# A graph layer on one core: TensorE's signals as drains, eight chunk sums in PSUM in two passes, feed-forward groups rewritten

## The edit

Where TensorE raised a semaphore on a matmul in the sort, in the placement and in the passes, it now does so with a `drain` behind it, less often. In the passes one signal covers four chunks (two in pass 2). Passes 3 and 4 multiply 256 columns in place of 257 (the last column counts edges, and the counts of passes 1 and 2 are kept in `inv`), and have eight places in PSUM, two in a bank. The sort columns that ride along in pass 1 are multiplied behind each group of four, from rings of 16 in place of 8. In the leaky step ScalarE makes both halves and VectorE merges them with one operation. In the feed-forward groups the transposes read the sums themselves, the mean is applied behind the second weights, one normalization is left in place of two (its variance is adjusted), ScalarE scales it, and gamma and beta are folded into the experts' first weights and biases and the router's during pass 4, so GpSimd's two operations go. TensorE's groups are unrolled, skip and residual rows have two buffers.

```diff
-    AB = 4
-    GP = 2
-    RING = 8
+    RING = (8, 16)
+    def width(p):
+        return FC if p < 2 else F
+    def banked(p):
+        return 4 if p < 2 else 8
+    def group(p):
+        return 2 if p == 1 else 4
-    LEAD = 6
+    LEAD = 8
...
+        def chunk_sum(p, k):
+            j = k % banked(p)
+            return PS[:, 4 + j, 0:FC] if p < 2 else PS[:, 4 + j // 2, (j % 2) * F:(j % 2 + 1) * F]
...
             def add_chunk(p, i, k, block_of):
-                if k % GP == 0:
-                    dve.wait_ge(s_mm[p], i * (U // GP) + (k // GP + 1))
+                if k % group(p) == 0:
+                    dve.wait_ge(s_mm[p], i * (U // group(p)) + (k // group(p) + 1))
                 dve.wait_ge(s_acc[p], i * U + (U + k))
-                a = accs[p % 2][:, ds(block_of[k], 1), :].rearrange("p a f -> p (a f)")
-                TT(a, a, PS[:, 4 + k % AB, 0:FC], ALU.add).then_inc(s_acc[p], 1)
+                a = accs[p % 2][:, ds(block_of[k], 1), 0:width(p)].rearrange("p a f -> p (a f)")
+                TT(a, a, chunk_sum(p, k), ALU.add).then_inc(s_acc[p], 1)
...
             for n in range(NR7):                       # ScalarE, leaky step
                 act.wait_ge(s_hz, n + 1)
-                A(positive[n % 2], accs[1][:, n * R7:(n + 1) * R7, 0:F], ACT.Relu).then_inc(s_hr, 1)
+                if n >= 2:
+                    act.wait_ge(s_fin, NR7 + n - 1)
+                a = accs[1][:, n * R7:(n + 1) * R7, 0:F]
+                A(negative[n % 2], a, ACT.Relu, scale=-1.0)
+                A(a, a, ACT.Relu).then_inc(s_hr, 1)
...
-            def scale_shift(q, par, n):                # GpSimd, feed-forward
-                pool.wait_ge(s_xh, q + 1)
-                v = xh[par][:, 0:n, :]
-                link(gp.tensor_tensor(v, v, fr["gb"][:, 0, :].unsqueeze(1).broadcast_to([P, n, F]), ALU.mult))
-                gp.tensor_tensor(v, v, fr["gb"][:, 1, :].unsqueeze(1).broadcast_to([P, n, F]), ALU.add).then_inc(s_xf, 1)
...
             def dve_second(q, par, n):                 # VectorE, feed-forward
-                link(TT(x2, fo["skip"][:, 0:n, :], PS[:, 2 + 2 * par:4 + 2 * par, :].rearrange("p a (b f) -> p (a b) f", f=F)[:, 0:n, :], ALU.add))
-                link(TS(low, x2, 0.0, a_col[:, 0:1], ALU.min, ALU.mult))
-                link(STT(out=x2, in0=x2, scalar=0.0, in1=fo["resid"][:, 0:n, :], op0=ALU.max, op1=ALU.add))
-                link(TT(x2, x2, low, ALU.add))
-                link(norm(lambda j: accs[1][:, ds(q * G + j, 1), 0:F].rearrange("p a f -> p (a f)"), lambda j: low[:, j, :], s_v1, s_d1, q, n))
-                norm(lambda j: low[:, j, :], lambda j: low[:, j, :], s_v2, s_d2, q, n).then_inc(s_xh, 1)
+                for j in range(n):
+                    m = STT(out=accs[1][:, ds(q * G + j, 1), 0:F].rearrange("p a f -> p (a f)"),
+                            in0=PS[:, 2 + 2 * par + j // 2, (j % 2) * F:(j % 2 + 1) * F], scalar=inv[:, 1, ds(q * G + j, 1)],
+                            in1=skips[par][:, j, :], op0=ALU.mult, op1=ALU.add)
+                m.then_inc(s_z, 1)
+                dve.wait_ge(s_d1, q * 2 + 1)
+                link(STT(out=x2, in0=x2, scalar=0.0, in1=resids[par][:, 0:n, :], op0=ALU.max, op1=ALU.add))
+                link(STT(out=x2, in0=low, scalar=sm["nega"], in1=x2, op0=ALU.mult, op1=ALU.add))
...
+                TS(rstd[:, 0, 0:n], mv[:, 0:n, 1], 1.0 + EPS, EPS * EPS, ALU.mult, ALU.add).then_inc(s_v1, 1)
...
             def histogram(o):                          # TensorE
...
-                    m.then_inc(s_hist, 1)
+                    if b % 2 or b == NB - 1:
+                        signal(s_hist)
...
             def rank(o, b):
...
-                    m = MM(bank, row_of[:, b, :], ln["carry"][:, h * HE:(h + 1) * HE], start=False, stop=True)
-                m.then_inc(s_rank, 1)
+                    MM(bank, row_of[:, b, :], ln["carry"][:, h * HE:(h + 1) * HE], start=False, stop=True)
...
             for b in range(NB):
                 rank(0, b)
+                signal(s_rank)
...
-            def product_pass(p, start, end, body=None):
+            def product_pass(p, start, end, body=None, columns=False):
...
-                        if k % GP == 0:
-                            pe.wait_ge(s_acc[p], i * U + (U + k + GP - AB))
-                        m = MM(PS[:, 4 + k % AB, 0:FC], ohg[:, k, :], gbuf[:, k, :], start=True, stop=True)
-                        if k % GP == GP - 1:
-                            m.then_inc(s_mm[p], 1)
+                        if k % group(p) == 0:
+                            pe.wait_ge(s_acc[p], i * U + (U + k + group(p) - banked(p)))
+                        MM(chunk_sum(p, k), ohg[:, k, :], gbuf[:, k, 0:width(p)], start=True, stop=True)
                         if body is not None:
                             body(i, k)
+                        if k % group(p) == group(p) - 1:
+                            signal(s_mm[p])
+                            if columns:
+                                for c in range(k + 1 - group(p), k + 1):
+                                    sort_column(1, i, c)
...
-            product_pass(3, 0, TURNS)
+            def fold_body(i, k):
+                if k == 4:
+                    pe.wait_ge(s_shift, i - FOLD + 3)
+                    for kt in range(KT):
+                        m = MM(PS[:, 0, :], fa_["shift"][:, kt, :], fr["w1"][:, ds(i - FOLD, 1), kt, :].rearrange("p a h -> p (a h)"),
+                               start=kt == 0, stop=kt == KT - 1)
+                    signal(s_fold)
+            product_pass(3, 0, FOLD)
...
+            product_pass(3, FOLD, FOLD + NE, fold_body)
+            product_pass(3, FOLD + NE, TURNS)
```

More of the change, by code:

```diff
@@ L92, in gps_layer @@
     G = 4
+    FOLD = 16
     ER = 4
@@ L182, in gps_layer @@
             "edges": ((2, EC), i32), "key16": ((EC,), f16), "pos": ((EC,), f32), "chunk0": ((EC,), f32),
[L183 to L186, removed]
+            "slot0": ((EC,), f32), "fa0": ((EC,), f32), "fb0": ((EC,), f32)})
+        ring0 = carve(gbuf_flat, {"ohc": ((RING[0], NC), f16), "ohs": ((RING[0], P), f16)})
+        ring1 = carve(region, {"ohc": ((RING[1], NC), f16), "ohs": ((RING[1], P), f16), "ti": ((2, EC), i32),
+                               "ohv": ((2 * RING[1], P), f16), "unp": ((NC,), i32)})
+        at_ohv = RING[1] * (NC + P) // 2 + 2 * EC
+        r["row_of"] = region[:, at_ohv:at_ohv + NB * P // 2].bitcast(f16).rearrange("p (b n) -> p b n", n=P)
+        for name in ("ti", "ohv", "unp"):
+            r[name] = ring1[name]
         ohc, ohs = [ring0["ohc"], ring1["ohc"]], [ring0["ohs"], ring1["ohs"]]
@@ L264, in gps_layer @@
         s_used = sem("s_used")
-        s_stat, s_sd, s_ln, s_xn, s_xt, s_xtc, s_t1, s_t1c, s_lnd, s_lnfree, s_xpad = [
-            sem(n) for n in ("s_stat", "s_sd", "s_ln", "s_xn", "s_xt", "s_xtc", "s_t1", "s_t1c", "s_lnd", "s_lnfree", "s_xpad")]
+        s_stat, s_sd, s_ln, s_xn, s_xtc, s_t1c, s_lnd, s_lnfree, s_xpad = [
+            sem(n) for n in ("s_stat", "s_sd", "s_ln", "s_xn", "s_xtc", "s_t1c", "s_lnd", "s_lnfree", "s_xpad")]
         s_g = [sem(f"s_g{k}") for k in range(U)]
@@ L280, in gps_layer @@
         s_fw = sem("s_fw")
-        (s_fl, s_gr, s_gt, s_gtc, s_u, s_v1, s_d1, s_v2, s_d2, s_xh, s_xf, s_xfd, s_xfree, s_xft, s_xftc, s_lg, s_lgc,
+        (s_gt, s_gtc, s_u, s_z, s_v1, s_d1, s_fold, s_shift, s_xf, s_xfd, s_xfree, s_xft, s_xftc, s_lg, s_lgc,
          s_ei, s_ed, s_ex, s_ecnt, s_etot, s_eoh, s_eohv, s_eused, s_eopen, s_esort, s_iw, s_ready,
          s_it, s_t1e, s_c1, s_up, s_b1, s_ge, s_t2, s_c2, s_dn, s_b2, s_scl, s_yfreed, s_add, s_od) = [sem(n) for n in (
-             "s_fl s_gr s_gt s_gtc s_u s_v1 s_d1 s_v2 s_d2 s_xh s_xf s_xfd s_xfree s_xft s_xftc s_lg s_lgc "
+             "s_gt s_gtc s_u s_z s_v1 s_d1 s_fold s_shift s_xf s_xfd s_xfree s_xft s_xftc s_lg s_lgc "
              "s_ei s_ed s_ex s_ecnt s_etot s_eoh s_eohv s_eused s_eopen s_esort s_iw s_ready "
              "s_it s_t1e s_c1 s_up s_b1 s_ge s_t2 s_c2 s_dn s_b2 s_scl s_yfreed s_add s_od").split()]
+        s_fl = [sem(f"s_fl{n}") for n in range(2)]
         s_ys = [sem(f"s_ys{k}") for k in range(ER)]
@@ L425, in load @@
             def load(q, par, n):
-                if not (isinstance(q, int) and q == 0):
-                    sp.wait_ge(s_v1, q)
+                if not (isinstance(q, int) and q < 2):
+                    sp.wait_ge(s_v1, q * 2 - 3)
                     settle(sp)
-                sp.dma_start(fo["skip"][:, 0:n, :], rows(skip_d, q * G, n)).then_inc(s_fl, 16)
-                sp.dma_start(fo["resid"][:, 0:n, :], rows(resid_d, q * G, n)).then_inc(s_fl, 16)
+                sp.dma_start(skips[par][:, 0:n, :], rows(skip_d, q * G, n)).then_inc(s_fl[par], 16)
+                sp.dma_start(resids[par][:, 0:n, :], rows(resid_d, q * G, n)).then_inc(s_fl[par], 16)
             def store(q, par, n):
@@ L440, in _ @@
             sp.wait_ge(s_fin, 3 * NR7 + 1)
-            load(0, 0, G)
```

(154 more changed lines are left out.)

51 lines of the change are left out of this document (25 added, 26 removed).

## What the kernel has to compute

```python
def _hconv(x, W, b, src, dst, n):              # used twice: W1, b1 and W2, b2
    xt = x @ W
    m = segment_sum(xt[src], dst, n) * Binv[:, None]
    out = segment_sum(m[dst], src, n) * Dinv[:, None]
    return out + b

def gnn(x):                                    # _prelu: x where x >= 0, else a * x
    h = _prelu(_hconv(x, W1, b1, src, dst, n), a)
    return _prelu(_hconv(h, W2, b2, src, dst, n) + x, a)

xn = _layernorm(x)
x = x + gnn(xn) + mix(xn)
# feed-forward, on y = _layernorm(x): it normalizes once more, routes, and runs two experts a row
yn = normalize(y) * gamma + beta
logits = yn @ Wr + br                          # top 2 of 8, softmax
x = x + sum_e w[e] * (gelu(yn @ W1[e] + b1[e]) @ W2[e] + b2[e])
```

## Baseline

| What | Value |
|---|---|
| Time, median of 3 runs | 8476.2 us (8424.28 to 8482.17) |
| The profiled execution: its own time, its span | 8530.96 us, 8529.2 us |
| Mean granted TensorE clock (1 is full) | 0.747 |
| TensorE: matmul busy, weight load busy | 4671.5 us (55%), 2899.7 us (34%) |
| VectorE busy | 3779.6 us (44%) |
| GpSimd busy | 4106.3 us (48%) |
| ScalarE busy | 1384.7 us (16%) |
| Adds of chunk sums (VectorE), first and last start | 1150.7 us, 7554.8 us |

### One profiled run, no edit

The page is one execution under the profiler, slowest core; times in us unless marked ns, Lnnn a source line. Parts: engine busy times, 40 slices in busy tenths (PEclk is TensorE's granted clock), DMA queues, the critical chain, the costliest instruction groups (busy, mean ns, idle before and its releaser), DMA issues. The chain is left out here.

```text
span 8529.2 us, 93336 instructions
## 1 busy us (share of the span) xinstructions
PE 4671.5 (55%) x16858; PEld 2899.7 (34%) x16859; DVE 3779.6 (44%) x11251; ACT 1384.7 (16%) x4213; POOL 4106.3 (48%) x4256
## 2 busy tenths in 40 slices
PE   3116966666666655565543454445344444454796
PEld 1004533333333323343332233333223222334564
DVE  5105754444444444454445444444433333467323
ACT  0004843333333300000000000000000000000242
POOL 3761034444444455565554566565555655532342
PEclk7558988888888867787776677777666666666898
DMA  2002012222222242232223333333532222231114
GB/s 85 0 17 76 0 42 58 58 58 58 58 58 58 58 108 79 80 88 81 81 76 77 102 110 109 109 108 107 135 106 82 84 82 82 82 73 51 33 62 130
DMA packets 330997, 639.22 MB, mean 75 GB/s; under 512 B 81808, under 2 KB 201444, under 8 KB 330448
## 3 DMA queue, kind: packets, MB, share of 16 engines
q0 software_dynamic: 191808, 490.67, 21.4%
q1 hardware_dynamic: 131396, 140.16, 5.0%
q10 hardware_dynamic: 7756, 7.97, 0.3%
HBM read 551.49 MB, written 87.01 MB: 75 GB/s over the span
## 5 line engine op out<-in xcount | busy, mean ns | idle before, releaser
L525 POOL DMA_INDIRECT gbuf<-table,idxb x3520 | 3355.9, 953 | 3010.9 <-ACT idxb L650 1440.7
L1342 PE MATMUL PS<-gbuf,ohg 128*128 128x257 f32 x7040 | 2528.3, 490 | 2904.4 <-DVE acc L940 1563.9
L1342 PEld LDWEIGHTS PS<-gbuf,ohg 128*128 128x128 f32 x7040 | 1558.6, 240 | 3798.9 <-DVE acc L940 1992.5
L940 DVE TENSOR_TENSOR acc<-acc,PS 128x257 f32 x3520 | 1496.0, 425 | 2988.5 <-remote 1430.8
L949 DVE TENSOR_SCALAR ohg<-iota,dl 128x128 f32<-128x128 f16 x2664 | 795.5, 305 | 497.4 <-issue 474.5
L1311 PE MATMUL PS<-region 128*128 128x440 f16 x3328 | 842.8, 380 | 0.0
L650 ACT COPY idxb<-idx 128x4 int32 (+1 forms) x884 | 168.0, 190 | 3701.9 <-DVE acc L940 2754.3
L640 ACT ACTIVATE region<-region,acc 128x128 f16<-128x128 f16 x838 | 336.4, 401 | 1292.1 <-DVE region L891 1109.5
L1311 PEld LDWEIGHTS PS<-region 128*128 128x128 f16 x3328 | 352.2, 106 | 329.5 <-issue 88.7
L534 POOL DMA_INDIRECT scattered_d<-acc x384 | 369.6, 963 | 142.0 <-issue 123.4
L890 DVE TENSOR_SCALAR region<-iota_c,acc 128x880 f16<-128x880 f16 x838 | 393.3, 469 | 53.0 <-issue 53.0
(11 more groups left out here) (282 smaller groups left out, 3804.6 us busy)
## 6 DMA issues: line engine op xcount, KB each, us to landing
gbuf<-table,idxb POOLq DMA_INDIRECT x3520
table<-acc SPq DMA_DIRECT2D x21, 896.0 KB, 6.7
region<-xt_d SPq DMA_DIRECT2D x98, 128.0 KB
gbuf<-ye_d SPq DMA_DIRECT2D x12, 1024.0 KB, 7.5
xpad_d<-acc SPq DMA_DIRECT2D x1, 6272.0 KB, 21.9
xn_d<-acc SPq DMA_DIRECT2D x49, 128.0 KB
xt_d<-acc SPq DMA_DIRECT2D x49, 128.0 KB
table<-acc SPq DMA_DIRECT2D x49, 128.0 KB
```

The lines of the kernel that those rows point to most:

```text
L525: gp.indirect_dma_start(gbuf[:, k, 0:F], None, tables[p], bass.IndirectOffsetOnAxis(idxb[:, k:k + 1], 0)).then_inc(s_g[k], 16)
L940: TT(a, a, PS[:, 4 + k % AB, 0:FC], ALU.add).then_inc(s_acc[p], 1)
L1342: m = MM(PS[:, 4 + k % AB, 0:FC], ohg[:, k, :], gbuf[:, k, :], start=True, stop=True)
```

## A guess before measuring

The prediction took a ring of waits between engines, not one engine's busy time, to bound the four passes. Its savings, less perhaps 20 us for folding gamma and beta, summed to about 1065 us off 8476: 7410 us, range 6950 to 7900.

## Timing with the edit

The kernel now needs 1.2% more time.

The changed kernel takes 8576.65 us (median of 10 runs) against 8471.78 us before (10 runs, measured beside it): ratio 1.0124, 95% interval 1.0106 to 1.0143. It is 1.2% slower. One of its ten runs, 9497.59 us at a granted clock of 0.58, fell into a slower state and is left out of the ratio. Its profiled run took 8577.8 us, with a span of 8575.8 us. The profiled run of before (8530.96 us) lies 59 us above its own median, so the two traces show only 47 us of the difference of 105 us.

What follows compares the result with a forecast made beforehand.

Steps and rivals of the forecast that it cites:

- The step that failed: VectorE's adds: 1430.8 us of "remote" waits, about 6 us in each of 220 turns, read as late matmul signals that drains would remove.
- Passes 3 and 4: Last two passes, eight chunks in PSUM: a turn falls from 25.4 to about 21.5 us, 430 us over 110 turns.
- Pass 2: Second pass, keeping pairs and four places in PSUM: about 3 us saved in 55 turns, 165 us.
- Pass 1: First pass, 34 us a turn, groups of four in only four places: 4 us saved in 52 turns, 200 us.
- The feared 40 us a turn: Pass 1 in the case for a slowdown: TensorE and VectorE alternate, at 40 us a turn against 34 us.
- the other side: Rival: late matmuls, not signals; drains empty the array every four chunks; ends near 8650 us; slower by over 1%: chance 0.04.
- The steps before the passes: Steps ahead of pass 1, said to have the same late signals: about 150 us saved.
- The feed-forward part: Feed-forward groups: second normalization (4.9 us) and two GpSimd steps go, steps merged; 9 us in 12 groups, 110 us.
- The leaky step: Leaky step, made by ScalarE and merged by VectorE: some 30 us saved.

## Looking back

### Why the prediction was wrong

**The step that failed.** The prediction read 1430.8 us of "remote" waits as matmul signals that arrive late, and let drains bring most of that back. In fact TensorE itself was late. Its matmuls are held up in the stretches in which GpSimd issues indirect DMAs, and a drain waits for held matmuls just as their own increments do. The delay goes with the number of matmuls ahead of the signal: 10.4 us for four of them in a counting step and 21.8 us for eight in a pass, where they take 1.0 and 2.0 us with no indirect DMA beside them. With drains VectorE's add waits 2600.7 us for them; with the drains taken out again and all else changed, 1630.9 us for "remote". With pass 4's gathers replaced by direct loads of as many bytes (from consecutive rows, so other rows are added), the pass fell from 1399 to 596 us and no drain was late; with unrelated indirect DMAs added to that, each group of four chunks was held for 18 us. The change touches no indirect DMA, so it could not take the hold away.

**The main cause of the slowdown** is the drains, with the places where they stand. They cost 1.6%: with increments on the matmuls again the kernel is at 0.9965 of the time before (0.9937 to 0.9992), with drains at 1.0124. A drain empties the array, and the next matmuls start behind it: in the sort of the first direction, where no indirect DMA runs, TensorE is idle for 36 of 386 us with drains and for 2 of 332 without, 54 us in all. By one execution of either, drains also cost 54 us in pass 2, 40 us in pass 4 and 29 us in placing, and give 63 us back in pass 1. Of these only pass 1's is well clear of what a stage varies by, and why drains help there is open; in pass 2 the drains also stand behind the matmuls that ride along, where the increments stood ahead of them.

**Passes 3 and 4** were to gain 430 us, with a turn near GpSimd's 20 us. By the traces they stayed as they were (-4 and +11 us, the fold of gamma and beta included, where pass 3 alone varies by 20 us between executions). GpSimd's rate was not the next bound: the hold comes from the gathers themselves, so more places in PSUM do not help while they run. With direct loads in place of the gathers they were worth only about 10 us in pass 4 (605 us for the kernel before, 596 for the changed one).

**Pass 2** was to gain 165 us and gained nothing: it took 1581 us, where the kernel before took 1511 us in its profile and 1574 us in another execution. With the drains undone it took 1527 us. How much of the 70 us is the change's is open.

**Pass 1** was to gain 200 us and gained 44. The feared 40 us a turn did not come: over the 52 turns with the sort it is 34.8 us, against 35.9 before. The mechanism that the prediction had put on the other side (late matmuls, not late signals) was the true one; its price was put in the wrong stage, so that its 8650 us lies near the measured 8577 is luck.

**The steps before the passes** were to gain 150 us. The first add came 75 us later, 53 us of it from the sort, whose drains had no price in the sum. The signals there were no more late by themselves than in the passes: with the small indirect DMAs that scatter part of the edges left out, the counting step beside them takes 25 us instead of 221.

**The feed-forward part** was to gain 110 us and gained 35. The saving on VectorE was real: VectorE is busy for 93 of 201 us in the groups, where it was for 184 of 226. But the chain moved to TensorE and ScalarE, as the timeline of the changed kernel shows in a group with one normalization:

```profile
7756.27 1.41 DVE L1144 BATCH_NORM_STATS2 fs<-acc 128x6 f32 x4 [0.15 <-DVE acc L1141]
...
7763.01 3.58 PE L1519 MATMUL PS<-region,gbuf 128*128 128x8 f32 x16 [6.02 <-ACT gbuf L754]
...
7766.64 0.19 DVE L1160 TENSOR_TENSOR fs<-PS,region 128x32 f32<-128x32 f32 x1 [6.78 <-PE PS L1519]
```

VectorE idles 6.78 us for the logits, which wait 6.02 us for ScalarE's copy. The sum had counted work removed from one engine as time of the chain.

**The leaky step** was to gain 30 us and gained 26 (84.4 to 58.3 us): the one term that came as forecast.

### What to carry to other kernels

A releaser that the profile cannot name is no evidence of a late signal: put a drain, or the same code in a stage without the suspected neighbour, beside it first. Here the two counting steps, equal code at 19 and 214 us in the profile of before, would have pointed to the scatter beside the second one without a run. Drains on TensorE are a measuring tool and a cost, about half a microsecond each in the sort; and where rows can come by direct DMAs, that is worth far more here (800 us in one pass, there with other rows) than any arrangement of signals and buffers that was tried.

### What the runs showed of the hardware

TensorE falls to about a tenth of its rate while GpSimd issues indirect DMAs one behind the other. Four matmuls of 416 columns and their drain took 10.4 us in the counting step of the second direction, beside the scatter, where they take 1.0 us in that of the first; with scatters of 4-byte numbers beside the direct loads, eight matmuls of 256 columns and their drain took 21.8 us, and 2.0 us without them. Both are 2.6 to 2.7 us a matmul. It is not the bytes (direct loads at 193 GB/s hold nothing) and not GpSimd's work as such (704 copies hold no drain). What in an indirect DMA does it, the making of its descriptors or their carrying out, is open.

The hold does not coincide with the issuing. It sets in late: in the second counting step the drains that end 48 and 50 us after the first scatter are on time, and those that end from 65 us on are 5 to 10 us late. It also ends late: in a turn of pass 4 whose 16 gathers GpSimd issues from 6874.8 to 6894.6 us, two groups end on time and the third is held until 6896.7 us; with the scatters beside the direct loads a group that started 10 us after the last one was still 11.3 us late. What keeps TensorE slow behind the last issue no run shows.

The granted clock goes with it: 0.67 to 0.75 in pass 4 with gathers, 0.53 to 0.55 with the scatters (mostly its 1.2 GHz level), where TensorE stands for most of the time, and 0.99 to 1.00 (2.4 GHz) with direct loads, where it is busy without long gaps. The clock level alone is not the hold: at the lower level in the second counting step, four matmuls and their drain took 1.6 us just before the hold set in, and 7 to 12 us in it.

The Trainium skill, SBUF — State Buffer, section "Who interferes with whom", has it that "PE and ACT never wait on anyone". That rule is about ports of SBUF, and no run here shows which part of the chip the wait is at; taken as a rule for the engine it does not hold here, and the measurement decides: 80 of 228 drains of pass 4 waited 8.1 us in the mean. The same section says that GpSimd and VectorE share ports and can block each other; the one-hots that went from 0.28 to 0.84 us beside GpSimd's copies agree.
